# A graph network layer: scaling by the inverse root on ScalarE, column by column, in place of VectorE

### What is the reference?

```python
def _layernorm(x, axis=-1, eps=1e-05):
    m = jnp.mean(x, axis=axis, keepdims=True)
    v = jnp.var(x, axis=axis, keepdims=True)
    return (x - m) / jnp.sqrt(v + eps)
...
# layer 0: sum edge_attr into the nodes src and dst, then an MLP
agg = agg.at[edge_index[0]].add(x_edge)
agg = agg.at[edge_index[1]].add(x_edge)
h = jnp.concatenate([x_node, agg], axis=1)
h = jax.nn.relu(h @ W1 + b1)
x_node_ = h @ W2 + b2
...
# layer 1: messages of the nodes dst, summed into the nodes src
alpha = (q[idx_j] * k[idx_j]).sum(axis=-1) / jnp.sqrt(jnp.asarray(FH, x.dtype))
alpha = alpha * (pair_mask * phi_r_cut)[:, None]
msg = alpha[:, :, None] * v[idx_j]
out = segment_sum(msg, segment_ids=idx_i, num_segments=n)
...
x = _layernorm(x + _L0_gnn_ref(...), axis=-1)   # this is x1
x = _layernorm(x + _L1_gnn_ref(...), axis=-1)
```

### What was edited?

The multiplication of dev by rstd moves from VectorE to ScalarE. VectorE did one tensor_tensor for all columns, with rstd broadcast; ScalarE does one activation for each column of 64, with that column's rstd as its scale. ScalarE's loop is split where the kept blocks end, as VectorE's was, and its node root moves ahead of the copy of the message sums.

```diff
--- before.py
+++ after.py
@@ -626,6 +626,26 @@
                 nc.scalar.activation(std[pre][0:n, 0:c], sqsum[pre][0:n, 0:c], ACT.Sqrt, scale=1.0 / F,
                                      bias=eps[0:n, 0:1]).then_inc(S[pre + "std"], 1)
 
+            def normalize(pre, i, off, kept=False):
+                k, s = at(i, off)
+                if not exists(k):
+                    return
+                n, c = size(pre, k)
+                act.wait_ge(S[pre + "rstd"], k + 1)
+                if pre == "e_":
+                    reuse(act, S["x_turned"], k - 1)
+                    reuse(act, S["qk"], k - 1)
+                    place = x1e[s]
+                elif kept or (isinstance(k, int) and k < HELD):
+                    place = held[:, bass.ds(k * JF, JF)]
+                else:
+                    reuse(act, x1_stored[off % 4], 16 * (i + off // 4 - HELD // 4))
+                    place = x1n[off % 4]
+                for j in range(c):
+                    last = nc.scalar.activation(place[0:n, j * F:(j + 1) * F], dev[pre][0:n, j * F:(j + 1) * F],
+                                                ACT.Identity, scale=rstd[pre][0:n, j:j + 1])
+                last.then_inc(S[pre + "x1"], 1)
+
             def copy_turned_x1(i, off):
                 k, s = at(i, off)
                 if not exists(k):
@@ -645,7 +665,7 @@
                 w = tiles(k) * F
                 nc.scalar.copy(pay[0][off % 4][:, 0:w], pay_ps[:, 0:w]).then_inc(chain[2]["pay"], 1)
 
-            def both_step(i, off):
+            def both_step(i, off, kept=False):
                 copy_turned(i, off, 0)
                 copy_turned_x1(i, off - 2)
                 relu(i, off - 1, 2)
@@ -656,8 +676,10 @@
                 copy_turned(i, off, 2)
                 relu(i, off, 1)
                 square("n_", i, off - 1 - BEHIND)
+                normalize("e_", i, off - 1)
+                root("n_", i, off - 1 - BEHIND)
                 copy_message(i, off - 3)
-                root("n_", i, off - 1 - BEHIND)
+                normalize("n_", i, off - 1 - BEHIND, kept)
                 stage_gidx(i, off + 3)
 
             act.wait_ge(S["weights_made"], 3)
@@ -668,7 +690,12 @@
                 stage_gidx(0, n)
             for n in range(8):
                 both_step(0, n)
-            with act.Fori(2, SB // 4 - 1) as i:
+            with act.Fori(2, (HELD + BEHIND) // 4) as i:
+                for n in range(4):
+                    both_step(i, n, kept=True)
+            for k in range(HELD + BEHIND, HELD + BEHIND + 4):
+                both_step(0, k)
+            with act.Fori((HELD + BEHIND) // 4 + 1, SB // 4 - 1) as i:
                 for n in range(4):
                     both_step(i, n)
             for k in range(SB // 4 * 4 - 4, SB + BEHIND + 2):
@@ -1029,25 +1056,14 @@
                 nc.vector.tensor_reduce(sqsum[pre][0:n, 0:c], v3(sq[pre][0:n, 0:c * F]), AX_X,
                                         ALU.add).then_inc(S[pre + "sqsum"], 1)
 
-            def normalize(pre, i, off, kept=False):
-                k, s = at(i, off)
+            def invert(pre, i, off):
+                k = at(i, off)[0]
                 if not exists(k):
                     return
                 n, c = size(pre, k)
                 dve.wait_ge(S[pre + "std"], k + 1)
+                reuse(dve, S[pre + "x1"], k)
                 nc.vector.reciprocal(rstd[pre][0:n, 0:c], std[pre][0:n, 0:c]).then_inc(S[pre + "rstd"], 1)
-                dve.wait_ge(S[pre + "rstd"], k + 1)
-                if pre == "e_":
-                    reuse(dve, S["x_turned"], k - 1)
-                    place = x1e[s][:, 0:c * F]
-                elif kept or (isinstance(k, int) and k < HELD):
-                    place = held[:, bass.ds(k * JF, JF)]
-                else:
-                    reuse(dve, x1_stored[off % 4], 16 * (i + off // 4 - HELD // 4))
-                    place = x1n[off % 4][0:n, :]
-                nc.vector.tensor_tensor(v3(place), v3(dev[pre][0:n, 0:c * F]),
-                                        rstd[pre][0:n, 0:c].unsqueeze(2).to_broadcast([n, c, F]),
-                                        ALU.mult).then_inc(S[pre + "x1"], 1)
 
             def message(i, off):
                 k, s = at(i, off)
@@ -1096,29 +1112,24 @@
                 z = zv_ps.rearrange("p (g f) -> p g f", f=2 * F)
                 split("msg", z[:, :, F:2 * F], z[:, :, 0:F], i, off)
 
-            def both_step(i, off, kept=False):
+            def both_step(i, off):
                 add_residual(i, off - 1, 0)
                 add_sums("e_", i, off + 1)
                 add_sums("n_", i, off + 1 - BEHIND)
                 sum_squares("e_", i, off - 1)
                 add_residual(i, off - 1, 1)
                 add_residual(i, off - 1, 2)
-                normalize("e_", i, off - 1)
+                invert("e_", i, off - 1)
                 message(i, off - 2)
                 deviate_message(i, off - 2)
                 sum_squares("n_", i, off - 1 - BEHIND)
                 split_message(i, off - 2)
-                normalize("n_", i, off - 1 - BEHIND, kept)
+                invert("n_", i, off - 1 - BEHIND)
 
             add_sums("e_", 0, 0)
             for n in range(8):
                 both_step(0, n)
-            with dve.Fori(2, (HELD + BEHIND) // 4) as i:
-                for n in range(4):
-                    both_step(i, n, kept=True)
-            for k in range(HELD + BEHIND, HELD + BEHIND + 4):
-                both_step(0, k)
-            with dve.Fori((HELD + BEHIND) // 4 + 1, SB // 4) as i:
+            with dve.Fori(2, SB // 4) as i:
                 for n in range(4):
                     both_step(i, n)
             for k in range(SB // 4 * 4, SB + BEHIND + 2):
```

### Where does the old version spend its time?

One profiled execution on the slowest core, in us unless ns is written; L12 is line 12 of the kernel. 1 busy time (PEld: TensorE's weight loads), 2 busy tenths in 40 slices (PEclk: granted clock), 3 DMA queues, 4 the chain that ended last, 5 costly groups with the idle time before them and its releaser, 6 DMA issues. The chain is left out here.

```text
span 3194.6 us, 49652 instructions
## 1 busy us (share of the span) xinstructions
PE 1568.0 (49%) x14858; PEld 1255.2 (39%) x14858; DVE 1693.2 (53%) x5071; ACT 932.3 (29%) x2650; POOL 2403.8 (75%) x1623
## 2 busy tenths in 40 slices
PE   0033333333333333333307787888878887878200
PEld 0033333333333333333305565566656665556100
DVE  0155555455545554555415666666666666666765
ACT  0022112111211121121103444444444444444322
POOL 0058888888888888888887888888888888887644
PEclk9655555555555555555557989888888888899655
DMA  9986556656566556656635556666666666666699
GB/s 280 282 223 149 113 110 127 123 110 125 113 122 125 110 113 130 118 110 116 113 44 163 154 154 156 159 160 169 172 173 174 171 170 172 172 170 164 208 354 330
DMA packets 505501, 511.28 MB, mean 160 GB/s; under 512 B 190243, under 2 KB 406451, under 8 KB 492967
## 3 DMA queue, kind: packets, MB, share of 16 engines
q1 hardware_dynamic: 309576, 395.40, 38.1%
q0 software_dynamic: 187680, 89.74, 25.4%
q10 hardware_dynamic: 8210, 25.75, 2.0%
HBM read 267.74 MB, written 242.99 MB: 160 GB/s over the span
## 5 line engine op out<-in xcount | busy, mean ns | idle before, releaser
L457 POOL DMA_INDIRECT table<-pays,targets x391 | 635.5, 1625 | 305.8 <-DMA table<-zeros 186.9
L457 POOL DMA_INDIRECT acc<-pays,targets x391 | 649.4, 1661 | 137.0 <-issue 127.5
L457 POOL DMA_INDIRECT table<-payd,targetd x391 | 607.9, 1555 | 119.2 <-issue 102.1
L482 POOL DMA_INDIRECT edge_rows<-table,gidx x391 | 402.2, 1029 | 126.3 <-issue 107.0
L735 PE MATMUL pair<-ident,cols 128*128 128x128 f32 x391 | 108.9, 434 | 592.3 <-ACT cols L544 592.3
L798 PE MATMUL pair<-xaT,w 128*128 128x512 f32 x588 | 368.1, 713 | 0.7 <-ACT xaT L596 0.7
L744 PE MATMUL pair<-parts,samed 128*128 128x64 bf16 x2928 | 169.3, 238 | 398.1 <-DVE samed L931 398.0
L808 PE MATMUL pair<-w2c,hT 128*128 128x64 f32 x2350 | 338.4, 294 | 1.9 <-ACT hT L604 1.8
L808 PEld LDWEIGHTS pair<-w2c,hT 128*128 128x128 f32 x2350 | 332.0, 218 | 3.8 <-ACT hT L604 2.7
L744 PEld LDWEIGHTS pair<-parts,samed 128*128 128x128 bf16 x2928 | 154.1, 128 | 412.9 <-DVE samed L931 412.9
L735 PEld LDWEIGHTS pair<-ident,cols 128*128 128x128 f32 x391 | 70.0, 218 | 607.3 <-ACT cols L544 488.2
(11 more groups left out here) (109 smaller groups left out, 2997.8 us busy)
## 6 DMA issues: line engine op xcount, KB each, us to landing
node_rows<-table SPq DMA_DIRECT2D x97, 1024.0 KB, 5.3
table<-zeros SPq DMA_DIRECT2D x4, 12672.0 KB, 69.0
table<-node_out SPq DMA_DIRECT2D x97, 512.0 KB
same_kept<-sames SPq DMA_DIRECT2D x97, 320.0 KB, 4.4
sames<-same_kept SPq DMA_DIRECT2D x97, 320.0 KB, 5.7
acc<-zeros SPq DMA_DIRECT2D x22, 1152.0 KB
node_out<-in_x SPq DMA_DIRECT2D x97, 256.0 KB
node_rows<-acc SPq DMA_DIRECT2D x36, 512.0 KB, 5.2
```

The costliest lines, as they stand in the source:

```text
L457: nc.gpsimd.indirect_dma_start(dest[:, :], bass.IndirectOffsetOnAxis(ap=target[c][off % 4][:, g:g + 1], axis=0), pay[c][off % 4][:, g * F: ...
L482: nc.gpsimd.indirect_dma_start(xg[off % 4][0:n, g * ROW:(g + 1) * ROW], None, table[:, :], bass.IndirectOffsetOnAxis(ap=gidx[off % 4][0:n, ...
```

### What were the times without the change?

| | before |
|---|---|
| median of 3 runs (lowest to highest) | 3200.16 us (3188.36 to 3205.89) |
| profiled execution: its time / its span | 3196.71 us / 3194.6 us |
| busy: GpSimd (POOL) | 2403.8 us (75%) |
| busy: VectorE (DVE) | 1693.2 us (53%) |
| busy: TensorE (PE) | 1568.0 us (49%) |
| busy: ScalarE (ACT) | 932.3 us (29%) |

### Faster or slower?

Run time went up by 7.1%.

| | before | after |
|---|---|---|
| median | 3199.8 us | 3432.19 us |
| ratio of after to before (95% interval) | | 1.0712 (1.0655 to 1.0768) |
| profiled span | 3194.6 us | 3430.2 us |
| a step of the second stage, from the counts of 2000 to 2600 us | 13.2 us | 15.4 us |

The kernel is 232.4 us slower. The first stage did not change: up to 1600 us the two profiles show the same work. The loss lies in the 98 steps of the second stage: from the first to the last start of ScalarE's node squares, one a step, it took 1251.5 us before and 1484.6 after, 233 us more. While GpSimd still gathers (the first 90 steps), that is a mean step of 13.2 us before and 15.6 after.

What follows compares the result with a forecast made beforehand. GpSimd bounds the kernel before at 13.26 us a step; afterwards a loop of 5.0 + 2.05 + 0.7 + 5.6 + 0.75 + 0.5 = 14.6 us does. The excess, 1.35 us over 98 steps, about 130 us, gives 3330 us, range 3260 to 3410.

Steps and rivals of the forecast that it cites:

- GpSimd is the limit before, at 13.26 us a step: Fused second stage, kernel before: GpSimd's scatters, gathers and their issue were said to set the step, 13.26 us.
- ScalarE has room for twelve activations: ScalarE, each second-stage step: twelve added 64-column activations take about 3.1 us, raising its work from 5.9 to 9.0 of 13.26.
- The loop through node scaling, copy and TensorE exceeds GpSimd's step: Second-stage step, inversion to inversion: ScalarE's node scaling before its copy makes 14.6 us, 1.35 over 13.26.
- handovers: Waits between engines around the second-stage loop: estimated at 0.5 us a step.
- TensorE's part of the loop: Second-stage step, TensorE from its node transposes to the end of its last projection: 5.6 us.
- The edge scaling delays TensorE's start by almost 2 us: Second-stage step: edge scaling behind the node square on ScalarE starts TensorE almost 2 us later, by estimate.
- there is slack behind that start: Second-stage step, after TensorE's delayed start: slack was claimed there, with no size given.
- The strongest way to not slower: Second stage: handovers are too long, the loop closes within 13.26 us, GpSimd stays limit, 3200 us; within 0.5%, chance 0.11.

### Why the prediction found the path and missed its price

The main cause of the 232 us: ScalarE scales the node rows in program order ahead of its next copy of turned rows, and TensorE's node transposes wait for that copy. This closes a loop through VectorE, ScalarE and TensorE that is longer than GpSimd's step, 13.89 us at full clock against 13.2. (The node transposes are TensorE's second group of transposes in a step, the edge transposes its first.) Scaling the same nodes on ScalarE one step later, behind the copy, took the time from 3432.19 to 3207.42 us, 1.0026 of before. How large the loss is depends on TensorE's clock: with extra multiplications in TensorE's two waits of a step (for x1 of the edges, and for ScalarE's copy) the granted clock rose from 0.81 to 1.00, and the changed kernel took 3284.8 us.

- **GpSimd is the limit before, at 13.26 us a step.** Right. Between 2000 and 2600 us it began each of its 364 transfers a mean of 0.30 us after the last, so it never stood waiting. Two neighbouring steps were about as long at a granted TensorE clock of 1.00 (13.42 us) and 0.75 (13.61); in their rows below the clock is the third number from the end. No run made GpSimd faster.

```profile
2494.67:2508.09 13.42, 9.54 (x84) 7.01 (x84) 8.02 (x22) 5.84 (x16) 10.99 (x8) 1.00 0.65 171
2508.09:2521.70 13.61, 12.47 (x84) 9.51 (x84) 8.17 (x23) 5.93 (x15) 11.17 (x8) 0.75 0.63 169
```

- **ScalarE has room for twelve activations.** Right. Eight columns of 64 took 2.02 us and four 1.05; ScalarE was busy for 342 of 600 us, and for 390 where the same work cost 0.3%. The Trainium skill, "ScalarE: Activation LUTs", section "What ACT_TABLE_LOAD costs", gives 186 ns and 0.833 ns an element for an activation with immediate scale and bias, 93 ns more for each operand that is a column, and 93 ns of overlap between neighbours. For 64 elements with one such operand this makes an estimate of 332 ns; the trace agrees, with 334.
- **The loop through node scaling, copy and TensorE exceeds GpSimd's step.** Right, and shown by moving the scaling. At full clock the loop is shorter than forecast: 13.89 us, not 14.6. In a step at a granted clock of 1.00 it was 4.89 us from the edge inversion to the node inversion (forecast 5.0), the scaling and the copy up to TensorE's start 2.63 (2.75), TensorE 5.62 (5.6), and from there to the end of the next edge inversion 0.71 (0.75). The forecast's further 0.5 us for handovers, an estimate, is in no trace: these four parts leave 0.04 us.
- **TensorE's part of the loop, from the start of its node transposes to its last hidden layer (`pair<-xaT,w`), 5.6 us.** This is the step that failed: the term was mis-sized, because I took it from a stretch at full clock and kept it for every step. In 40 steps of the changed kernel between 2000 and 2600 us it took a mean of 6.93 us, from 5.62 at full clock to 10.55 in a step at a mean granted clock of 0.64 (2334.77 to 2345.32), which was 18.85 us long. With the two waits filled it was 5.62 or 5.63 us in every step. On average the steps of the changed kernel took 15.6 us, not 14.6, and the miss would have been larger if the forecast had not been 0.7 us too long at full clock: two errors partly cancelled.
- **The edge scaling delays TensorE's start by almost 2 us, "but there is slack behind that start".** The delay is right: from the edge inversion to the edge transposes it was 3.06 us in a step at a granted clock of 1.00, and 0.96 in the kernel before, 2.1 less. The slack was too simple. At full clock it is there: TensorE waited another 1.85 us for ScalarE's copy in the changed kernel. At half clock the first part of the step uses it up: in one such step the edge transposes began at 2301.16 and the node transposes at 2306.30, without a wait in between. The later start also closes a loop of its own, through TensorE, the edge inversion and the edge scaling: with only the edges scaled on ScalarE a step took 11.8 us at a granted clock of 1.00, but 13.5 at 0.87, a little more than GpSimd's 13.2.
- **The strongest way to not slower**, the loop closing within GpSimd's step, did not happen: even at full clock it was 13.9 us against 13.2, and the kernel 2.75% slower than before.

So of 7.1%, about 2.7% is the loop at full clock, and the other 4.4% is TensorE at half clock on it. The split is by the kernel with both waits filled, which has extra multiplications; nothing that slows TensorE's clock alone was tried. The kernel before had slow stretches too, as the step at 0.75 above shows; there VectorE's wait for the gather took them up.

The edge scaling on ScalarE costs little by itself: with the edges alone there the kernel took 3206.32 us, 1.0029 of before. That is not because TensorE's clock costs nothing there, but because its loop, half-clock stretch included, comes out about as long as GpSimd's step. The same holds with all scaling on ScalarE and the nodes a step later: 13.5 us at 0.87, 11.8 or 11.9 at 1.00, and GpSimd idle for 1.20 us ahead of a step's first scatter. That this loop limits the two kernels is read from their traces, and no run tested it.

### What carries over to other kernels?

An engine with time to spare can still be the wrong place for an operation: ask which instruction comes next in its program order, and who waits for that one. Here the same twelve activations cost 7.1% with eight of them in front of a copy, and 0.3% with these behind it. When a change makes TensorE part of the limiting loop, price its part at both clock levels that the trace shows, as a stretch that was hidden may run at half speed. And two kernels that take the same time need not have the same limit.

### What did the runs show of the hardware?

Where TensorE's half-clock stretch lies in a step counts for more than the mean clock. Filling the first of its two waits, that for x1 of the edges, with extra multiplications raised the granted clock from 0.81 to 0.83 and made the changed kernel slower, from 3432.19 to 3506.78 us, as the slow stretch moved behind the other wait, onto the loop. Putting the edge scaling back on VectorE also made it slower, 3686.4 us: the two waits, 2.5 us and up to 1.9 us a step, became one of up to 4.4, and the granted clock fell to 0.68. In the kernel before, where GpSimd sets the step, two neighbouring steps at 1.00 and 0.75 took 13.42 and 13.61 us; with only the edges on ScalarE, two at 1.00 and 0.87 took 11.83 and 13.51.

The levels are two. In the changed kernel the granted clock was 0.50 from 2332 to 2345 us and 1.00 from 2318.7 to 2331. The thirty small multiplications of a step took 1.78 us at the one and 1.05 at the other, eight projections 1.81 and 1.00; groups of a length in between hold a change. The Trainium skill, "TensorE: Matmul & The Clock Gate", Part 1 under "What's actually happening", says that the array's clock is gated to 1.2 or 2.4 GHz by how busy it has lately been. The trace agrees: extra work in the waits brought the stretch to 1.00. Extra multiplications whose results nobody reads made a kernel 147 us faster, and the one with only the nodes on ScalarE 343 us faster.
